# Projection matmuls rotate over four PSUM banks instead of two

### What is the reference?

```python
def reference(x, W_in, ..., W_proj, ...):         # x: (2, 8192, 1024) f32
    # attention part: diagonal scan over the sequence
    h = x @ W_in.T + b_in
    s_t = s_{t-1} * exp(-softplus(log_A)) + B_p * h_t
    out = (C_p * s) @ W_out.T + b_out
    a = layernorm(out) * gamma + beta
    x = layernorm(x + a)
    # feed-forward part, Wq = round(W/scale)*scale, scale = max|W|/127
    h = x @ Wq_fc.T + b_fc + 2 * (x @ A_fc.T) @ B_fc.T      # 1024 -> 4096
    h = gelu(h)
    h = h @ Wq_proj.T + b_proj + 2 * (h @ A_proj.T) @ B_proj.T   # 4096 -> 1024
    return layernorm(x + h)
```

### What was edited?

The projection's blocks rotate over four banks, pW2, pW3, pA, pB, where they rotated over pW2 and pW3. The order of all instructions, and the number of matmuls and evictions, is as before; only the bank of the blocks `j` = 2, 3, 6, 7 is another. pA and pB stay in the ring of `fc_quarter` as well.

```diff
         FCRING = [(pA, "pA"), (pB, "pB"), (pW[0], "pW0"), (pW[1], "pW1")]
-        PJRING = [(pW[2], "pW2"), (pW[3], "pW3")]
+        PJRING = [(pW[2], "pW2"), (pW[3], "pW3"), (pA, "pA"), (pB, "pB")]
...
             for j in (range(NCH) if js is None else js):
-                pX, pk = PJRING[j % 2]
+                pX, pk = PJRING[j % 4]
...
         def pj_evac(sub, j, first):
             zsl = slice(sub * TT, (sub + 1) * TT)
-            pX, pk = PJRING[j % 2]
+            pX, pk = PJRING[j % 4]
```

### What does the profiler show before the change?

One profiled execution on the slowest core, in us unless ns is written; L12 is line 12 of the kernel. 1 busy time (PEld: TensorE's weight loads), 2 busy tenths in 40 slices (PEclk: granted clock), 3 DMA queues, 4 the chain that ended last, 5 costly groups with the idle time before them and its releaser, 6 DMA issues.

```text
span 1291.0 us, 9491 instructions; the slowest of 8 cores (1275.2 to 1291.0 us)
## 1 busy us (share of the span) xinstructions
PE 771.3 (60%) x2945; PEld 294.6 (23%) x3002; DVE 481.5 (37%) x428; ACT 480.7 (37%) x578; POOL 57.7 (4%) x93
## 2 busy tenths in 40 slices
PE   0010153055057565938898699477658499986992
PEld 0000000010022221313343244123213134432330
DVE  0640179556236346043240302464730721302034
ACT  1011597089336223422614251364234044141502
POOL 0001000022100000000000000000000000001000
PEclk9999999999999766978999799789669689987995
DMA  7943489423531502331431345042034116115001
GB/s 212 336 145 130 143 271 326 144 95 119 169 140 34 205 24 69 127 130 40 157 129 65 128 144 184 5 158 98 1 130 134 62 66 205 56 66 179 17 1 65
DMA packets 50580, 158.50 MB, mean 123 GB/s; under 512 B 2674, under 2 KB 2804, under 8 KB 48468
## 3 DMA queue, kind: packets, MB, share of 16 engines
q1 hardware_dynamic: 26980, 73.85, 17.1%
q0 software_dynamic: 18352, 73.57, 16.4%
q10 hardware_dynamic: 5200, 10.49, 2.4%
HBM read 128.70 MB, written 29.36 MB: 122 GB/s over the span
## 4 chain that ended last, share of the span: by engine, by line
PE 51%; DMA 17%; DVE 10%; ACT 9%; issue 5%; DVEq 4%; ACTq 3%; SPq 0%; POOL 0%; POOLq 0%
PE pW L132 31%; PE pA L132 7%; PE pB L132 7%; DMA wstg<-winT 4%; DVEq L131 4%; ACTq L131 3%; PE pst L132 3%; PE pbc L132 2%; DMA wproje<-qbuf 2%; ACT gsq L132 2%; DMA wstg<-woutT 2%; DVE sot L132 2%; DVE sstb L132 2%; DVE samax L132 1%; DVE sxt L132 1%
## 5 line engine op out<-in xcount | busy, mean ns | idle before, releaser
L132 DVE TENSOR_TENSOR gaf<-pW,gaf 128x512 f32<-128x512 f32 x32 | 22.1, 692 | 226.1 <-PE pW L132 226.1
L132 PE MATMUL pW<-sG,gwout 128*128 128x512 bf16 x244 | 68.4, 421 | 56.7 <-ACT gaf L132 55.2
L132 PE MATMUL pW<-sG,gx 128*128 128x512 bf16 x379 | 91.8, 383 | 0.3
L132 DVE TENSOR_TENSOR pst<-pst,srow_ab 1x512 f32<-1x512 f32 x12 | 8.5, 705 | 220.5 <-ACT srow_ab L132 140.8
L132 DVE TENSOR_REDUCE samax<-wraw 128x1 f32<-128x1024 f32 (+1 forms) x40 | 74.3, 1859 | 42.3 <-DMA wraw<-wfcT 35.3
L132 PE MATMUL pW<-sG,gb 128*128 128x512 bf16 x379 | 86.6, 379 | 5.8 <-ACT sG L132 4.2
L132 PE MATMUL pW<-sbfA,swout 128*128 128x512 bf16 x250 | 68.2, 437 | 28.0 <-ACT sot L132 13.8
L132 PE MATMUL pA<-sbfA,swin 128*128 128x512 bf16 x153 | 44.9, 440 | 63.7 <-DMA swin<-wine 37.6
L132 ACT ACTIVATE wraw<-wraw,sscal 128x1024 f32<-128x1024 f32 (+1 forms) x40 | 66.5, 1662 | 32.1 <-DVE sscal L132 32.1
L132 DVE TENSOR_SCALAR qbuf<-wraw 128x1024 bf16<-128x1024 f32 (+1 forms) x40 | 40.6, 1015 | 94.8 <-ACT wraw L132 68.8
L132 ACT ACTIVATE sG<-pW,sbfc,sscal 128x512 bf16<-128x512 f32 x64 | 49.7, 776 | 53.6 <-PE pW L132 53.1
(11 more groups left out here) (117 smaller groups left out, 1228.4 us busy)
## 6 DMA issues: line engine op xcount, KB each, us to landing
wraw<-wfcT SPq DMA_DIRECT2D x4, 4096.0 KB, 37.6
s<-wfce SPq DMA_DIRECT2D x8, 2048.0 KB, 8.0
wraw<-wprojT SPq DMA_DIRECT2D x6, 2048.0 KB, 16.2
gx<-wproje SPq DMA_DIRECT2D x6, 2048.0 KB, 8.8
gb<-wproje POOLq DMA_DIRECT2D x6, 2048.0 KB, 9.6
wfce<-qbuf POOLq DMA_DIRECT2D x8, 1024.0 KB, 9.1
wproje<-qbuf POOLq DMA_DIRECT2D x32, 256.0 KB, 2.3
gwin<-wfce SPq DMA_DIRECT2D x4, 2048.0 KB, 8.9
```

What stands on the lines that cost most here:

```text
L132: ins = getattr(eng, method)(*args, **kwargs)
```

### How fast was the old version?

| | |
|---|---|
| median of 3 runs | 1293.19 us (1292.0 to 1342.02) |
| the profiled execution | 1292.81 us |
| its span on the slowest core (core 6) | 1291.0 us; the 8 cores 1275.2 to 1291.0 us |
| TensorE matmul busy | 771.3 us (60%) |
| VectorE busy | 481.5 us (37%) |
| ScalarE busy | 480.7 us (37%) |
| GpSimd busy | 57.7 us (4%) |
| mean granted TensorE clock, cores | 0.896 to 0.902 |
| data moved by DMA | 158.50 MB, mean 123 GB/s |
| matmul into pW from sG and gwout | x244, 68.4 us busy, 56.7 us idle before, 55.2 of them until ScalarE's gaf |
| matmul into pW from sG and gx | x379, 91.8 us busy, 0.3 us idle before |

### What was expected?

The prediction took TensorE to set the pace where the change acts, idle 55.2 us in four waits for gaf. Blocks gave 28 us and restarts 1.5, about 29 us less: 1264 us, range 1259 to 1275.

### What happened to the run time?

Change in run time: -2.2%.

The kernel takes 1262.97 us (median of 9 runs, 1257.62 to 1272.68) where it took 1292.66 us (median of 10). The ratio is 0.9784, 95% interval 0.9755 to 0.9813, or 28 us less; the two medians as they stand differ by 29.7 us. The prediction said 1264 us. In a few executions of the experiments (1304 to 1394 us) the cores of one die show a lower granted clock, 0.80 to 0.89, and the ratios leave such runs out (here the one of 1342.02 us before), the medians don't.

A forecast was written before the change was run, and what follows sets the result against it.

The forecast's parts named there:

- The releases don't move, so each wait shrinks by 6.9 us, four times 6.9 is 28 us: At TensorE's four waits for gaf: blocks 2 and 3 run inside, block 4 starts where block 2 did; 28 us less.
- In the short waits the restart may fall away, I add 1.5 us: Behind the two short waits: first 8 matmuls at lower clock may speed up, up to 1.6 us each; 1.5 added.
- pA and pB are empty again when fc_quarter follows, so nothing is lost: At fc_quarter after block 7: block 6's bank has a whole block's time to empty, block 7's half; no loss.
- The way to the other side: Behind the waits, a weight load or fc_quarter's wait eats the gain: about 1290 us; slower by over 2%, chance 0.02.

### Why was the prediction right?

The outcome was 28 us less, forecast as 29. The main cause is the one that the prediction named: TensorE could go on with blocks 2 and 3 of a projection half while block 0 could not yet be evicted, in four places where it had stood still for 55.2 us in all. Two of these places are long (17.4 us each: block 0 may not be evicted before VectorE has finished the head of a layer norm), two are short (10.8 and 9.7 us: it has to wait for a store). It was shown in three ways. The waits fell to 21.2 us in all while the ends of the long ones stayed where they were: the blocked matmul starts 18.4 to 18.5 us after the second broadcast of the layer norm on every core, before and after. With the number of banks as the only difference, the time went down with the number of blocks that fit into the wait: 1292.8 us with two banks, 1280.4 with three, 1263.0 with four, 1236.0 with six. And with four banks in the projection halves without a wait and two in the others, the kernel took 1290.2 us, the other way round 1266.5 us.

**"The releases don't move, so each wait shrinks by 6.9 us, four times 6.9 is 28 us": right for the stages.** A stage here is such a projection half, from its first matmul to that of the next part, as the median over the 8 cores. The two long ones shortened by 7.2 us each: 6.9 for two blocks, and 0.3 for one drain of TensorE less (two steps from block to block took 3.72 us before, one did after, where 3.46 is usual). In the short ones the release did move somewhat: it came 10.6 to 12.2 us after the second broadcast before and 10.6 to 12.3 after, and in the last place 1.2 to 1.4 us later on four of the 8 cores. The wait of a long one fell by 8.7 us (17.38 to 8.68), because the first block in it ran partly at the lower of TensorE's two clock levels (granted clock 0.60 from 568.1 to 571.0) and took 5.2 us (568.06 to 573.21) where 3.46 is usual. That cost nothing, since it lies inside the wait. This is a trap in the reading: the gain is not how much the wait shrinks, but how much earlier the stage behind it begins.

**"In the short waits the restart may fall away, I add 1.5 us": too small.** It fell away in both. After the remaining 1.64 and 2.22 us of idle time 8 matmuls took 1.89 us, where they had taken 3.39 and 3.57. That is 3.2 us, and these two stages shortened by 9.2 and 8.3 us, together 17.5, which is twice 6.9 and 3.7 more (about 0.5 of it for two drains less). The granted clock of the stretch from block 4 to the next quarter was 1.00 of 2.4 GHz (725.8 to 740.1), and 0.93 in the stretch before the change from block 2 on (731.3 to 754.1). The two views stand here, first before, then after (window, its length, PE busy and count, PEld, DVE, ACT, POOL, the granted clock, DMA share, GB/s):

```profile
731.30:754.10 22.80, 22.45 (x94) 9.63 (x97) 0.00 (x0) 3.30 (x6) 2.37 (x3) 0.93 0.69 231
```

```profile
725.80:740.10 14.30, 14.13 (x64) 6.11 (x64) 0.00 (x0) 3.14 (x6) 2.18 (x3) 1.00 0.68 220
```

The Trainium skill, page "TensorE: Matmul & The Clock Gate", section "Wait — 56ns, not 53.3ns?", gives 426.7 ns from start to start of a matmul with 512 columns at 1.2 GHz and 215.7 ns at 2.4 GHz. The trace agrees: a block of 16 takes 3.46 us, 216 ns each, and the 8 behind a long wait 3.37 us (585.51 to 588.88), 421 ns each, 1.3% below the page's figure, at a granted clock of 0.50.

**"pA and pB are empty again when fc_quarter follows, so nothing is lost": right about the banks, wrong about the loss.** No new wait for pA or pB appeared. But the two quarters of the feed-forward behind each of the four stages became longer, 140.1 us together against 135.8, and 4.3 us of the gain went back. Behind the first long wait it is the clock: the second of the two f32 broadcasts in the next layer norm took 1.12 us before, at a granted clock of 1.00, and 2.07 after, at 0.50. The lines are those of TensorE before

```profile
616.29 1.12 PE L132 MATMUL pbc<-srow_ab,so1f 1*128 1x512 f32 x2 [1.58 <-ACT sab L132]
617.34 5.31 PE L132 MATMUL pW<-sscr,gwin 128*128 128x512 bf16 x16
```

and after:

```profile
610.42 2.07 PE L132 MATMUL pbc<-srow_ab,so1f 1*128 1x512 f32 x2 [1.57 <-ACT sab L132]
612.41 5.61 PE L132 MATMUL pW<-sscr,gwin 128*128 128x512 bf16 x16
```

Nearly the same idle time (1.58, 1.57 us) stands ahead of both, yet only the second broadcast is at the low clock; it is so on all 8 cores (1.11 to 1.12 us before, 2.06 to 2.07 after). The 16 matmuls behind it are slow in both (3.62 us is usual), so the low clock was there before as well, and now begins earlier. Behind the first short one, a wait of 2.51 us for GELU before was followed by 1.90 us for 8 matmuls, and one of 2.23 us after by 3.57:

```profile
763.68 1.90 PE L132 MATMUL pA<-sscr,gwin 128*128 128x512 bf16 x8 [2.51 <-ACT sG L132]
```

```profile
749.52 3.57 PE L132 MATMUL pA<-sscr,gwin 128*128 128x512 bf16 x8 [2.23 <-ACT sG L132]
```

That is the slowest core. In the same execution the other cores had the same gap of 2.23 to 2.24 us there, and the 8 matmuls behind it took 1.90 us on three of them and 3.23 to 3.27 on four. With six banks the same stages took 135.1 us, so the loss is no price of sharing pA and pB. What decides when the clock falls there is not settled.

**The sum.** Forecast: 28 + 1.5, taken as 29. Found by the stages: the four halves with a wait gave 31.9 (27.7 for the eight blocks, about 3.2 for the restarts, about 1 for drains), the quarters behind took back 4.3, and the four other projection halves gave 1.0, 28.6 in all. The 28 for the blocks was right. The rest, forecast as 1.5, came to 0.9, but out of 5.2 gained and 4.3 lost: that it came out so near is luck.

**The way to the other side**, the freed time eaten by a weight load or by a wait for pA and pB, did not come about. Behind the first changed place TensorE waits for no weight load in either trace, and its waits for GELU fell from 9.2 to 8.7 us in all.

### What carries over to other kernels?

The depth of a PSUM ring is not set by how long an eviction takes (0.6 us against 3.46 us of matmuls per block would say two banks) but by the longest time for which an eviction can't begin: here TensorE stood still for up to 17.4 us, when its target is another stage's input or a store's source. Look for the few large waits of TensorE for an eviction, divide the wait by the time of a block, and give the ring up to as many more banks as that, of those that are idle in this stage. Here that is 17.4 / 3.46, five; with four more than before the waits were down to 3.5 us in all, and a fifth was not tried. Take what is gained from the start of the first blocked matmul and of the stage behind, not from the idle time alone.

### What did the runs show of the hardware?

Idle gaps of a similar length left TensorE's clock high or low. In one and the same place, a wait for GELU in the quarters behind the first short wait, 8 matmuls took 1.90 us after 2.51 us of idle time with two banks (7 of 8 cores). With four banks, after 2.23 to 2.24 us, they took 1.90 us on three cores and 3.23 to 3.57 on five, in one execution. Behind the waits for an eviction they took 1.89 us after up to 2.7 us of idle time, and 3.1 to 3.6 us after 4.3 us and more. As medians over the cores this scatter made the stages behind the waits 0.6 to 1.4 us longer with four banks than with two; with six banks none was longer.

Where the kernel makes TensorE drain before it opens a bank again, the step from block to block takes 0.26 us more (3.72 us against 3.46), so a longer ring also pays a little where it removes no wait: 1.0 us over four projection halves. No run took the drain out by itself.
